# A recurrent vision tower's tail: values and products ahead of one group's reads, and that group's sums moved from ScalarE and GpSimd to VectorE

## The edit

Six edits, all in the tail. On TensorE `vr` of tile 78 goes ahead of the reads of group 17, and `vr` of tile 84 and the products of groups 20 and 21 go ahead of the reads of group 18. States of tiles 80 to 84 are kept in memory of their own, so their sums don't wait for reads of tiles 72 to 76. Reads of tiles 80 and 81 go to one PSUM bank and those of 82 to 84 to another, with a signal after tile 81. The scaled sums of group 18 are done on VectorE (`add_out`), not as copies on ScalarE and one sum on GpSimd. VectorE's, ScalarE's and GpSimd's orders are rewritten to match.

```diff
--- before.py
+++ after.py
@@ -212,6 +212,8 @@
         h2 = [spare[:, (H_SLOTS + i) * width:(H_SLOTS + i + 1) * width] for i in range(H2_SLOTS)]
         result = [spare[:, (H_SLOTS + H2_SLOTS + i) * width:(H_SLOTS + H2_SLOTS + i + 1) * width]
                   for i in range(OUT_SLOTS)]
+        at = (H_SLOTS + H2_SLOTS + OUT_SLOTS) * width
+        last_state = spare[:, at:at + len(LAST_TILES) * 2 * E].rearrange("p (k a e) -> p k a e", a=2, e=E)
 
         conv_ps = [pb("conv0"), pb("conv1")]
         turn_ps = pb("turn")
@@ -316,9 +318,12 @@
         def shift_of(t):
             return ln2_shift[:, ln2_col(t):ln2_col(t) + 1]
 
-        def out_bank(g):
-
-            return {LAST - 1: turn_ps, LAST: conv_ps[0], LAST + 1: vr_ps}.get(g, out_ps)
+        def out_bank(t):
+
+            g = t // PER_GROUP
+            if g >= LAST:
+                return conv_ps[0] if t < LAST_TILES[2] else vr_ps
+            return turn_ps if g == LAST - 1 else out_ps
 
         def turn_bank(g):
             return turn_ps if g <= LAST else conv_ps[0]
@@ -326,6 +331,10 @@
         def vr_bank(t):
 
             return conv_ps[1] if t >= TAIL + PER_GROUP and t % 2 == 0 else vr_ps
+
+        def state_of(t, half):
+
+            return last_state[:, t - LAST_TILES[0], half] if t in LAST_TILES else state[:, t % STATE_SLOTS, half]
 
         def rho_of(t):
             return last_rstd[:, t - LAST_TILES[0]:t - LAST_TILES[0] + 1] if t in LAST_TILES else rstd[
@@ -529,9 +538,15 @@
                     pe.wait_ge(state_ready, min(states_to(t), states_to(TILES - 1) - 1))
                     for half in range(2 if t < TILES - 1 else 1):
                         a = half * B
-                        last = pe.matmul(out_bank(g)[a:a + B, at:at + E], g_t[:, g % G_SLOTS, at + a:at + a + B],
-                                         state[:, t % STATE_SLOTS, half], start=True, stop=True, skip_group_check=True)
-                last.then_inc(out_done, len(tiles))
+                        last = pe.matmul(out_bank(t)[a:a + B, at:at + E], g_t[:, g % G_SLOTS, at + a:at + a + B],
+                                         state_of(t, half), start=True, stop=True, skip_group_check=True)
+
+                    if t == LAST_TILES[1]:
+                        last.then_inc(out_done, 2)
+                if g < LAST:
+                    last.then_inc(out_done, PER_GROUP)
+                if g > LAST:
+                    last.then_inc(out_done, 3)
 
             def step(t):
                 g, i = t // PER_GROUP, t % PER_GROUP
@@ -564,23 +579,20 @@
                 pe.wait_ge(state_ready, states_to(TAIL - 1))
                 products(g)
                 vr(TAIL + 5)
+                vr(TAIL + 6)
                 pe.wait_ge(h2_ready, tile_no(TAIL - PER_GROUP - 1))
                 reads(g - 1)
-                vr(TAIL + 6)
                 vr(TAIL + 7)
 
                 pe.wait_ge(h_ready, GROUPS)
                 products(g + 1)
-                vr(TAIL + 8)
-                vr(TAIL + 9)
-                vr(TAIL + 10)
-                vr(TAIL + 11)
-                pe.wait_ge(h2_ready, tile_no(TAIL - 1))
-                reads(g)
-                vr(TAIL + 12)
+                for t in LAST_TILES:
+                    vr(t)
                 pe.wait_ge(state_ready, states_to(TAIL + 3))
                 products(LAST)
                 products(LAST + 1)
+                pe.wait_ge(h2_ready, tile_no(TAIL - 1))
+                reads(g)
                 pe.wait_ge(state_ready, states_to(TAIL + 7))
                 reads(g + 1)
                 reads(LAST)
@@ -684,7 +696,7 @@
             def out_copy(t):
                 g, at = t // PER_GROUP, (t % PER_GROUP) * E
                 act.wait_ge(out_done, tile_no(tiles_of(g)[-1]))
-                act.activation(tile_of(h2, H2_SLOTS, t), out_bank(g)[:, at:at + E], ACT.Identity,
+                act.activation(tile_of(h2, H2_SLOTS, t), out_bank(t)[:, at:at + E], ACT.Identity,
                                scale=rho_of(t)).then_inc(out_scaled, 1)
 
             def finish_cls():
@@ -717,21 +729,21 @@
                 high(LAST)
                 rows_out(LAST + 1)
                 values_out(TAIL + 5)
+                high(LAST + 1)
                 values_out(TAIL + 6)
+                finish_next(TAIL - 15)
                 values_out(TAIL + 7)
-                high(LAST + 1)
-                for t in range(TAIL - 15, TAIL - 11):
+                finish_next(TAIL - 14)
+                finish_next(TAIL - 13)
+                for t in LAST_TILES[0:4]:
+                    values_out(t)
+                finish_next(TAIL - 12)
+                values_out(TILES - 1)
+                for t in range(TAIL - 11, TAIL - 7):
                     finish_next(t)
-                for t in LAST_TILES:
-                    values_out(t)
-                finish_next(TAIL - 11)
-                for t in range(TAIL, TAIL + 4):
+                for t in tiles_of(LAST - 1):
                     out_copy(t)
-                for t in range(TAIL - 10, TAIL - 8):
-                    finish_next(t)
-                for t in range(TAIL + 4, TAIL + 8):
-                    out_copy(t)
-                for t in range(TAIL - 8, LAST_TILES[0]):
+                for t in range(TAIL - 7, LAST_TILES[0]):
                     finish_next(t)
                 finish(TILES - 1).then_inc(result_ready, 1)
                 act.wait_ge(stored[LAST % OUT_SLOTS], 32 * (LAST // OUT_SLOTS))
@@ -796,20 +808,18 @@
             def first_state(t):
 
                 dve.wait_ge(first_done, t + 1)
-                if t >= STATE_SLOTS:
+                if STATE_SLOTS <= t < LAST_TILES[0]:
                     dve.wait_ge(out_done, tile_no(t - STATE_SLOTS))
                 dve.wait_ge(state_ready, states_to(t - 1))
                 at = (t % PER_GROUP) * E
-                dve.tensor_tensor(state[:, t % STATE_SLOTS, 0], banks_of(t)[0][:, at:at + E], state[:, (t - 1) % STATE_SLOTS, 1],
-                                  ALU.add).then_inc(state_ready, 1)
+                dve.tensor_tensor(state_of(t, 0), banks_of(t)[0][:, at:at + E], state_of(t - 1, 1), ALU.add).then_inc(state_ready, 1)
 
             def second_state(t):
 
                 dve.wait_ge(second_done, t + 1)
                 dve.wait_ge(state_ready, states_to(t) - 1)
                 at = (t % PER_GROUP) * E
-                dve.tensor_tensor(state[:, t % STATE_SLOTS, 1], banks_of(t)[1][:, at:at + E], state[:, t % STATE_SLOTS, 0],
-                                  ALU.add).then_inc(state_ready, 1)
+                dve.tensor_tensor(state_of(t, 1), banks_of(t)[1][:, at:at + E], state_of(t, 0), ALU.add).then_inc(state_ready, 1)
 
             def ln1_moments(tiles):
                 dve.wait_ge(ln1_stats_ready, tiles[-1] // PER_GROUP + 2)
@@ -825,18 +835,18 @@
 
             def add_out(t):
                 g, at, a = t // PER_GROUP, (t % PER_GROUP) * E, P if t < TILES - 1 else B
-                bank = out_bank(g)
-                dve.wait_ge(out_done, tile_no(tiles_of(g)[-1]))
+                bank = out_bank(t)
+                dve.wait_ge(out_done, tile_no(LAST_TILES[1] if t in LAST_TILES[0:2] else TILES - 1 if g >= LAST else tiles_of(g)[-1]))
                 if t % PER_GROUP == 0 and g >= H2_SLOTS:
                     dve.wait_ge(result_ready, g - H2_SLOTS + 1)
                 dve.scalar_tensor_tensor(tile_of(h2, H2_SLOTS, t)[0:a], bank[0:a, at:at + E], rho_of(t)[0:a],
                                          tile_of(h, H_SLOTS, t)[0:a], ALU.mult, ALU.add).then_inc(h2_ready, 1)
 
             def ln2_stats_of(t):
-                if TAIL <= t < LAST_TILES[0]:
-                    dve.wait_ge(pool_h2_ready, t // PER_GROUP - TAIL // PER_GROUP + 1)
+                if t // PER_GROUP == LAST - 1:
+                    dve.wait_ge(pool_h2_ready, 1)
                 else:
-                    dve.wait_ge(h2_ready, tile_no(t if t < TAIL else t - 2 * PER_GROUP))
+                    dve.wait_ge(h2_ready, tile_no(t if t < LAST_TILES[0] else t - PER_GROUP))
                 dve.bn_stats(ln2_stats[:, ln2_col(t)], tile_of(h2, H2_SLOTS, t)).then_inc(ln2_stats_ready, 1)
 
             def add_cls():
@@ -931,51 +941,56 @@
                 second_state(TAIL + 1)
                 ln1_stats_of(LAST_TILES[4])
                 first_state(TAIL + 2)
-                ln2_affine(g - 2)
+                ln1_moments(LAST_TILES)
                 second_state(TAIL + 2)
-                ln1_moments(LAST_TILES)
+                ln1_variance(LAST_TILES, last_var[:])
                 first_state(TAIL + 3)
-                ln1_variance(LAST_TILES, last_var[:])
                 add_out(TAIL - 4)
                 second_state(TAIL + 3)
                 add_out(TAIL - 3)
+                ln2_affine(g - 2)
+                add_out(TAIL - 2)
+                add_out(TAIL - 1)
                 first_state(TAIL + 4)
-                add_out(TAIL - 2)
+                ln2_stats_of(TAIL - 4)
                 second_state(TAIL + 4)
```

(44 more changed lines are left out.)

## The computation

```python
# tokenizer: h[b, t, :] = conv8x8((concat(x, 4 shifts) - mean) * rsqrt(var) * gamma + beta, W) + b
h = concatenate([broadcast(cls_tok), h], axis=1)          # (64, 170, 128)
x = layernorm(h)
q, k, v = x @ Wq.T, x @ Wk.T, x @ Wv.T                     # per token
def step(S, qkv):                                          # S is 128 x 128, shared by all images
    S = S + 0.01 * einsum('bd,be->de', v_t, k_t)
    return S, einsum('de,be->bd', S, q_t)
h = h + scan(step, memory0, (q, k, v))
h = h + ffn(layernorm(h))
```

## Baseline

| what | before |
|---|---|
| time, median of 3 runs (lowest to highest) | 227.39 us (227.32 to 227.43) |
| the profiled execution: its time / its span | 227.42 us / 225.6 us |
| mean granted TensorE clock | 0.977 of full speed |
| TensorE matmul busy | 198.7 us (88%) |
| VectorE busy | 152.6 us (68%) |
| ScalarE busy | 114.0 us (51%) |
| GpSimd busy | 160.1 us (71%) |
| stretch 212 to 216 us: TensorE, VectorE, ScalarE, GpSimd busy | 1.30, 3.96, 3.38, 2.29 us |
| stretch 216 to 220 us: the same | 0.00, 2.52, 3.29, 2.18 us |

### Profiler output for the unedited kernel

One profiled execution on the slowest core, in us unless ns is written; L12 is line 12 of the kernel. 1 busy time (PEld: TensorE's weight loads), 2 busy tenths in 40 slices (PEclk: granted clock), 3 DMA queues, 4 the chain that ended last, 5 costly groups with the idle time before them and its releaser, 6 DMA issues.

```text
span 225.6 us, 4908 instructions
## 1 busy us (share of the span) xinstructions
PE 198.7 (88%) x1558; PEld 169.4 (75%) x1558; DVE 152.6 (68%) x752; ACT 114.0 (51%) x252; POOL 160.1 (71%) x126
## 2 busy tenths in 40 slices
PE   0299997899899999999999999999999999998700
PEld 0289896778788899888888888899888888887500
DVE  2558984251666876677695786588667769688771
ACT  6003211245344454656745666574567566467971
POOL 1039969899983799968999759849999353263550
PEclk9999999999999999999999999999999999999955
DMA  6999966922204004243044422022102202202255
GB/s 165 367 437 416 422 256 105 349 113 51 109 0 161 3 0 165 47 148 105 5 120 130 160 49 46 3 48 49 45 2 49 48 3 48 46 4 46 49 116 124
DMA packets 16527, 26.00 MB, mean 115 GB/s; under 512 B 1303, under 2 KB 13261, under 8 KB 16246
## 3 DMA queue, kind: packets, MB, share of 16 engines
q1 hardware_dynamic: 15820, 25.18, 34.9%
q10 hardware_dynamic: 682, 0.51, 0.7%
HBM read 19.77 MB, written 5.92 MB: 114 GB/s over the span
## 4 chain that ended last, share of the span: by engine, by line
PE 65%; DMA 12%; POOL 10%; DVE 6%; issue 2%; ACT 2%; POOLq 1%; SPq 0%; DVEq 0%; ACTq 0%
PE conv L463 29%; DMA rows<-x_windows 12%; PE vr_ps L505 11%; PE outs L532 9%; PE first_ps L515 8%; POOL scaled L384 7%; PE turn L495 4%; DVE scaled L384 2%; PE conv L469 2%; POOL g_low L1101 1%; PE conv L505 1%; ACT values L668 1%; POOL rstd L1111 1%; DVE state L811 1%; DVE state L803 1%
## 5 line engine op out<-in xcount | busy, mean ns | idle before, releaser
L463 PE MATMUL conv<-scaled,wt 128*128 128x256 f32 (+3 forms) x460 | 116.0, 372 | 9.9 <-DMA wt<-weight 9.9
L384 POOL TENSOR_TENSOR scaled<-rows,gam 128x832 f32<-128x832 f32 x60 | 93.8, 1587 | 6.3 <-PE conv L463 4.1
L463 PEld LDWEIGHTS conv<-scaled,wt 128*128 128x128 f32 x460 | 77.2, 193 | 18.0 <-DMA wt<-weight 9.9
L668 ACT ACTIVATE values<-vr_ps,rstd 128x256 f32<-128x256 f32 x78 | 36.9, 474 | 65.1 <-PE vr_ps L505 54.9
L1111 POOL TENSOR_TENSOR rstd<-var,powers 128x8 f32<-128x8 f32 (+2 forms) x20 | 30.4, 1519 | 23.9 <-DVE var L823 23.9
L803 DVE TENSOR_TENSOR state<-first_ps,state 128x128 f32<-128x128 f32 x80 | 23.3, 291 | 30.9 <-PE first_ps L515 26.1
L676 ACT ACTIVATE images<-images,ln_shift,ln_gain 128x128 f32<-128x128 f32 x82 | 38.0, 488 | 1.6 <-DVE ln_shift L874 1.6
L505 PE MATMUL vr_ps<-w_high,g_low 128*128 128x256 f32 x80 | 32.1, 401 | 0.2 <-ACT values L668 0.2
L1101 POOL TENSOR_TENSOR g_low<-g_t,g_high 128x512 fp32r<-128x512 f32 x21 | 26.8, 1275 | 5.1 <-ACT g_high L655 4.3
L792 DVE BATCH_NORM_STATS2 ln_stats<-images 128x6 f32<-128x128 f32 x85 | 23.7, 284 | 6.9 <-ACT images L662 6.7
L811 DVE TENSOR_TENSOR state<-second_ps,state 128x128 f32<-128x128 f32 x80 | 22.6, 282 | 2.1
(11 more groups left out here) (149 smaller groups left out, 240.3 us busy)
## 6 DMA issues: line engine op xcount, KB each, us to landing
rows<-x_windows SPq DMA_DIRECT2D x13, 864.0 KB, 5.7
out<-images SPq DMA_DIRECT2D x40, 128.0 KB, 2.4
images<-x_rows SPq DMA_DIRECT2D x3, 624.0 KB, 22.0
images<-x_rows SPq DMA_DIRECT2D x1, 1456.0 KB, 13.1
images<-x_rows SPq DMA_DIRECT2D x1, 1248.0 KB, 15.5
images<-x_rows SPq DMA_DIRECT2D x1, 832.0 KB, 19.6
small<-smalls SPq DMA_DIRECT2D x1, 512.0 KB, 8.6
terms<-parked SPq DMA_DIRECT2D x3, 168.0 KB
```

What stands on the lines that cost most here:

```text
L384: return eng.tensor_tensor(scaled[:, s, at:at + N], window, gains, ALU.mult)
L463: last = pe.matmul(conv_ps[g % 2][:, at:at + n * B], wt[:, s], scaled[:, s, a % RING:a % RING + n], start=first, stop=(g < EARLY and s == ...
L668: act.activation(values[:, t % VALUE_SLOTS].rearrange("p a e -> p (a e)"), vr_bank(t)[:, 0:2 * E], ACT.Identity, scale=rho_of(t)).then_inc ...
```

## Timing with the edit

The kernel needs nearly the same time, 0.41% less.

| what | before | after |
|---|---|---|
| time, median (lowest to highest) | 227.41 us (227.22 to 227.91), 6 runs | 226.34 us (226.21 to 226.86), 6 runs |
| ratio, 95% interval | 1 | 0.9959 (0.9949 to 0.9969) |
| the profiled execution: time / span | 227.42 / 225.6 us | 226.39 / 224.6 us |
| TensorE, VectorE, ScalarE, GpSimd busy | 198.7, 152.6, 114.0, 160.1 us | 197.8, 153.4, 113.0, 158.8 us |
| mean granted TensorE clock | 0.977 | 0.977 |

The kernel became 0.41% faster, 1.07 us.

A forecast was written before the change was run, and what follows sets the result against it. No bandwidth bounds it: after 208 us a relay runs from TensorE through VectorE to GpSimd's powers, scalings and stores. Terms -0.67 + 1.04 - 0.25 = +0.1 us on group 19's variance; expected 227.4 us, between 226.8 and 227.8.

The forecast's parts named there:

- TensorE hands over 0.67 us earlier: On TensorE: tile 84's value product starts at 207.33 instead of 208.00 us, so products and tile 80's first sum follow 0.67 earlier.
- The four sums cost VectorE 1.04 us and save it 0.25 us of waiting: On VectorE: group 18's sums add about 0.26 us each, 1.04 together; a 0.25 us wait for GpSimd's sums goes.
- strongest way to the other side: On VectorE: group 18's sums fill latency gaps between state sums, cost only half, and the kernel takes 226.8 us.
- A second path by GpSimd's power of group 18: Group 18's affine step waits for a power starting about 215.4 us, ending near 216.4, level with VectorE at group 19's variance.
- From the variance on, the rest moves as one piece: After group 19's variance: the end follows from it (power 1.01 us); the variance moves +0.1 us from 216.67.
- The sums' move to VectorE: Group 18's four sums come back to VectorE: 1.04 us added, 0.25 us of waiting for GpSimd removed.

## Review

### Why the prediction was wrong

The prediction was no change, 227.4 us; measured were 226.34 us, 1.07 us less. The main cause is in two parts. TensorE's products of group 20, which VectorE adds one by one into the running state, moved ahead of the reads of group 18 and came 0.70 us earlier, of which VectorE gave back 0.38 and not 0.79 as predicted; and the last stores landed 0.56 us sooner, where the prediction held that piece fixed. Between the two profiled executions the span fell by 1.04 us: 0.15 lay ahead of group 19's products, -0.70 + 0.38 in the relay, -0.01 between the variance and the last scaling, and -0.56 behind it. The 0.15 is no more than executions differ by: over the eight kernels profiled, group 19's products start anywhere between 203.56 and 203.94 us.

- **TensorE hands over 0.67 us earlier: right.** From the first product of group 19 to the first product of group 20 it takes 4.14 us instead of 4.84. With only the reads of group 18 put back in front it was 4.84 again, and the kernel took 227.23 us instead of 226.34.
- **The four sums cost VectorE 1.04 us and save it 0.25 us of waiting: this step failed.** The step, as put: "one adds about 0.26 us in a row, 1.04 us together", beside a chain that "keeps its pace of 0.41 to 0.46 us a step". But that pace already has room for one operation in each gap: dependent state sums start 0.40 us apart with nothing between them and 0.46 with a sum of group 18 between, so a sum in the gap costs 0.06 us. From the first state sum of tile 80 to the variance of group 19 VectorE took 7.30 us instead of 6.92: +0.38, not +0.79. The chain of state sums took 3.67 us instead of 3.62, for the four sums cost it little and its wait for GpSimd was gone. The other 0.33 came behind it, for a reason that the prediction didn't count: the sums took the gaps in which group 18's statistics had stood. Three of these now take 0.70 us behind the chain (213.03 to 213.73), while one sum of tile 80, about 0.26, moved into a gap, and some short waits went. With the same sums in a row behind the chain the stretch took 8.29 us, and the kernel 227.41. The prediction named cheap sums in the gaps as its strongest way to the other side, and gave it 226.8 us; the chain alone would have led to about 227.1 (227.41 - 0.33).
- **A second path by GpSimd's power of group 18: it formed, and bound nothing.** The power ended at 216.02 us, and VectorE came to the step behind it at 216.05.
- **From the variance on, the rest moves as one piece: this failed too, by 0.56 us.** The step was in the clause "from which the end follows". Up to the last scaling it held: 4.50 us before and 4.49 after. From the last scaling to the end it took 4.46 us before and 3.90 after. In the kernel before, ScalarE's and SyncE's last stores are issued 0.04 us apart and one increment of their common semaphore lands 0.69 us after the rest. After the change SyncE is still busy issuing a store of group 19 when the last scaling ends, because that scaling now comes nearer behind it; its last store goes out 0.15 us behind ScalarE's, and no increment is late. Six waits on semaphores that had long reached their values, ahead of SyncE's store in the kernel before, put the two stores 0.25 us apart, and it took 226.77 us, 0.54 us less than before; its end piece took 3.99 us. So a change at SyncE's last store alone takes the long end away. That the spacing does the same in the changed kernel is argued from its trace and not isolated, and of its 0.56 us this accounts for 0.47.
- **The sums' move to VectorE: no gain of its own, and almost no cost.** With the sums of group 18 back on ScalarE and GpSimd, and their statistics behind the last state sum, the kernel took 226.52 us and VectorE's stretch 7.26 us, against 226.34 and 7.30. The prediction charged this part 0.79 us.

What makes the one increment late is not settled. In the trace of before an 8 KB instruction fetch ran among ScalarE's last packets, and four of them ended behind it, the last at 224.35 us. In three traces with the stores 0.15 us apart or more (the kernel after, the one with the reads put back in front, the one with SyncE's store later) ScalarE's packets were through 0.6 us or more before the fetch ended. The Trainium skill, "DMA: Bandwidth & Descriptors", section "Queues, rings and completion order", says that each DMA engine takes the queues that have work in turn, a packet at a time, and that a semaphore's increment lands only behind every earlier write of that engine; by that rule a fetch in front of ScalarE's last packets on one engine would hold one of the increments, and the trace of before agrees with one increment of the shared semaphore at 225.13 us and the rest by 224.44. A trace of another kernel agrees too: with ScalarE and VectorE held at their ends until the stores had landed, the stores were 0.03 us apart, but in the profiled execution ScalarE's packets were through at 224.00 us, just as the fetch began, and the last increment came 0.18 us behind the one ahead of it (224.61 and 224.43). The other executions of that kernel came out in two heaps, 226.8 to 226.9 us and 227.4 to 227.9. So the spacing of the stores isn't the whole condition. All these traces fit the reading that the end is long when ScalarE's packets fall behind the fetch, but no run moved the fetch, so this is argued and not shown. Which DMA engine carried what isn't in the traces, and the opposite test, with six waits ahead of ScalarE's store, didn't move that store and so tells nothing.

### What to carry to other kernels

Count an operation that goes between two dependent ones by how much it widens their spacing, not by its own time: the same four sums cost 0.06 us each in such gaps and 0.26 in a row. Then ask what stood in the gap before, for it has to go somewhere: here three statistics went behind the chain and cost 0.70 us. Don't take the piece from the last computation to the end as rigid: look at when each landing comes, and at the order and spacing of the last stores of different queues. Compare stages within one trace, from a common start, for two executions can be up to 0.38 us apart before the stage begins, while the stages themselves repeat within 0.01 us (the chain up to group 20's products took 4.84 us in all four kernels with the reads in front).

### What the runs showed of the hardware

- A dependent 128x128 sum on VectorE, which takes 0.29 us, starts 0.40 us behind the one ahead of it, while independent scaled sums that each take 0.34 us start 0.26 us apart (four in 1.12 us).
- A store of 160 KB that was issued 0.2 us later, by six satisfied waits ahead of it, ended the kernel 0.54 us sooner, with 3.2 us from issue to landing instead of 3.9.
- The 8 KB instruction fetch near the end comes 2.62 to 2.87 us after ScalarE's last store is issued in all eight kernels profiled, and stays there when two engines are held back from their ends.
- Six waits on satisfied semaphores moved SyncE's store by 0.2 us and didn't move ScalarE's.
